# Decoder layer with a top-2 mixture of experts: rounded high parts and rests for W1 and W2 instead of W3, bias rows per tile

**Profiler page.** The page is one execution under the profiler, slowest core; times in us unless marked ns, Lnnn a source line. Parts: engine busy times, 40 slices in busy tenths (PEclk is TensorE's granted clock), DMA queues, the critical chain, the costliest instruction groups (busy, mean ns, idle before and its releaser), DMA issues.

```text
span 1502.6 us, 27935 instructions
## 1 busy us (share of the span) xinstructions
PE 1295.6 (86%) x8082; PEld 858.6 (57%) x8159; DVE 1049.4 (70%) x3195; ACT 671.8 (45%) x1771; POOL 678.0 (45%) x933
## 2 busy tenths in 40 slices
PE   4489899899899899899899898842999999999980
PEld 2266576576576576576576565442566665666650
DVE  5778767767767767767767767687566666666656
ACT  1166656656656656656656656522112112121210
POOL 2135425425425424524534524305466666666654
PEclk9689999999999999999999999965999999999995
DMA  4300000000000001001001000463132222322327
GB/s 158 99 2 15 29 29 15 29 29 15 29 30 15 29 9 35 29 2 43 29 1 43 2 1 30 163 230 120 36 49 45 46 48 43 49 43 48 47 41 227
DMA packets 58268, 74.46 MB, mean 50 GB/s; under 512 B 9104, under 2 KB 45456, under 8 KB 57776
## 3 DMA queue, kind: packets, MB, share of 16 engines
q1 hardware_dynamic: 42096, 54.21, 10.7%
q0 software_dynamic: 16064, 18.93, 7.8%
HBM read 51.06 MB, written 22.05 MB: 49 GB/s over the span
## 4 chain that ended last, share of the span: by engine, by line
PE 65%; DVE 17%; ACT 8%; issue 7%; DMA 2%; POOL 1%; SPq 0%; DVEq 0%; POOLq 0%; ACTq 0%
PE PS L700 16%; PE PS L633 10%; PE PS L723 7%; PE PS L617 7%; PE PS L544 6%; ACT arena L790 5%; PE PS L607 4%; DVE arena L987 3%; PE PS L534 2%; ACT w3L L766 2%; PE PS L479 2%; PE PS L714 2%; PE PS L505 2%; PE PS L471 2%; DVE w3H L996 1%
## 5 line engine op out<-in xcount | busy, mean ns | idle before, releaser
L1371 POOL TENSOR_SCALAR arena<-arena 128x512 f32<-128x512 f32 (+3 forms) x512 | 277.3, 546 | 414.4 <-DVE arena L992 411.1
L790 ACT ACTIVATE arena<-arena 128x512 f32<-128x512 f32 (+3 forms) x512 | 285.4, 558 | 158.4 <-DVE arena L987 154.3
L700 PE MATMUL PS<-arena 128*128 x572 | 271.3, 597 | 0.7 <-DVE arena L1240 0.7
L987 DVE CUSTOM_DVE_ANT_0 arena<-PS,cst 128x512 f32<-128x512 f32 (+3 forms) x512 | 243.6, 476 | 9.9 <-PE PS L607 9.8
L617 PE MATMUL PS<-cst,arena 128*128 128x128 f32 x1280 | 224.7, 288 | 19.1 <-ACT arena L809 10.5
L607 PE MATMUL PS<-w3L 64*128 64x512 f32 (+3 forms) x1536 | 190.2, 353 | 12.5 <-DVE arena L987 12.1
L617 PEld LDWEIGHTS PS<-cst,arena 128*128 128x128 f32 x1280 | 142.2, 143 | 101.1 <-issue 47.1
L871 ACT ACTIVATE hTH<-PS 128x512 fp32r<-128x512 f32 x71 | 42.4, 597 | 323.8 <-PE PS L714 323.8
L1410 POOL DMA_INDIRECT sum_rows<-arena,scatter_l x71 | 114.7, 1616 | 116.3 <-DVE arena L1264 110.1
L633 PE MATMUL PS<-arena 128*64 128x512 f32 (+3 forms) x1024 | 154.8, 443 | 8.9 <-DVE w3L L902 8.1
L809 ACT ACTIVATE arena<-PS 128x512 f32<-128x512 f32 (+3 forms) x256 | 110.2, 430 | 112.6 <-PE PS L617 112.6
(11 more groups left out here) (158 smaller groups left out, 2146.9 us busy)
## 6 DMA issues: line engine op xcount, KB each, us to landing
arena<-in_xT SPq DMA_DIRECT2D x8, 512.0 KB, 3.7
arena<-in_cT SPq DMA_DIRECT2D x8, 512.0 KB, 4.7
arena<-in_x SPq DMA_DIRECT2D x8, 512.0 KB, 3.9
x_rows<-arena SPq DMA_DIRECT2D x8, 512.0 KB, 3.0
sum_rows<-arena SPq DMA_DIRECT2D x8, 512.0 KB, 4.1
arena<-in_W3T SPq DMA_DIRECT2D x1, 4096.0 KB, 15.4
arena<-in_W1T SPq DMA_DIRECT2D x4, 1024.0 KB, 18.7
arena<-in_b SPq DMA_DIRECT2D x2, 2048.0 KB, 10.8
```

The source lines that it names most:

```text
L700: last = mm(PS[:, bank + h, :], xgT[:, h, k * P:(k + 1) * P], w_e[:, k * FF:(k + 1) * FF], start=k == 0, stop=k == DC - 1)
L790: A(prob[:, b, 0:n], prob[:, b, 0:n], ACT.Exp, bias=smin[:, b:b + 1], scale=-1.0, accum_out=ssum[:, b:b + 1]).then_inc(a_e, 1)
L987: V.tensor_tensor_reduce(prob[:, b, 0:n], PS[:, score_bank(r, u), 0:n], cst[:, C_MASK + SEQ - n:C_MASK + SEQ], 1.0, 3.0 * FAR, ALU.add, AL ...
L1371: G.tensor_scalar(prob[:, b, 0:n], prob[:, b, 0:n], sinv[:, b:b + 1], 1.0, ALU.mult, ALU.mult).then_inc(g_n, 1)
```

**Timings so far.**

| | before |
|---|---|
| median of 3 runs | 1507.19 us (1507.16 to 1508.12) |
| profiled execution | 1504.39 us, its span 1502.6 us |
| mean granted TensorE clock | 0.949 |
| busy: PE, PEld | 1295.6 us (86%), 858.6 us (57%) |
| busy: DVE, ACT, POOL | 1049.4 us (70%), 671.8 us (45%), 678.0 us (45%) |
| chain that ended last | PE 65%, DVE 17%, ACT 8%, issue 7%, DMA 2% |
| share of L700 (up products) in the chain | 16% |
| share of L723 (down product) in the chain | 7% |
| first and last scatter of the tile loop | start at 1064.0 and 1462.7 us |
| L1124 (rests of W3, VectorE, 8 times) | 9.07 us of the chain, from 992.3 us |
| DMA, GB/s in the tile loop | 36 to 49 in the slices of the page |
| landing of a 256 KB load (L446) | 4.1 us |

**Task.**

```python
def _moe(x, Wg, W1, b1, W2, b2, W3, b3):        # H=256, DFF=512, E=8, K=2
    xt = x.reshape(-1, Hm)                      # 4096 tokens
    topv, topi = jax.lax.top_k(xt @ Wg.T, K)
    w = jax.nn.softmax(topv, axis=-1)
    comb = jnp.einsum('tke,tk->te', jax.nn.one_hot(topi, E, dtype=x.dtype), w)
    g = jnp.einsum('th,efh->etf', xt, W1) + b1[:, None, :]
    v = jnp.einsum('th,efh->etf', xt, W2) + b2[:, None, :]
    h = jax.nn.silu(g) * v
    eo = jnp.einsum('etf,ehf->eth', h, W3) + b3[:, None, :]
    out = jnp.einsum('eth,te->th', eo, comb)
```

**Change tried.** The splitting moves from W3 to W1 and W2. ScalarE rounds all parts of W1 and W2; VectorE makes the rests of W1 where it made those of W3; GpSimd makes those of W2 (two before the last layer norm's rstd, six after). The up products become six fp32r matmuls each in place of two float32 ones; the down product becomes four float32 ones in place of twelve fp32r ones. The transposed tokens are split per tile: ScalarE copies them rounded, VectorE then subtracts; hidden_rest falls away. The memory no longer holds b1 and b2 spread over the partitions for all experts: the SyncE queue reads the tile's expert number and fetches both rows of 512, spread over 128 partitions (256 KB each), per tile. W3 is loaded last.

```diff
-        w3H, w3L = (sb(name, [P, NE * FC * DIM], F32R) for name in ("w3H", "w3L"))
-        ZH, ZL = (w3H[:, n * PAIRS * SEQ:(n + 1) * PAIRS * SEQ].rearrange("p (a b) -> p a b", b=SEQ) for n in range(2))
-        QH, QL, KH, KL = (w3L[:, n * 2 * SEQ:(n + 1) * 2 * SEQ].rearrange("p (a b) -> p a b", b=SEQ) for n in range(4))
-        wOH, wOL = (w3L[:, 8 * SEQ + n * PAIRS * DIM:8 * SEQ + (n + 1) * PAIRS * DIM].rearrange("p (a b) -> p a b", b=DIM)
+        w1H, w2H = (sb(name, [P, NE * DC * FF], F32R) for name in ("w1H", "w2H"))
...
-        hTH, hTL = (sb(name, [P, FF], F32R) for name in ("hTH", "hTL"))
-
-        ARENA = 32 * 1024
-        arena = sb("arena", [P, ARENA])
+        hT = sb("hT", [P, FF])
+
+        ARENA = 32 * 1024 + 512
+        with nc.sbuf_tensor("arena", [P, ARENA], F32) as arena:
+            pass
+        w1L, w2L = (sb(name, [P, NE * DC * FF], F32R) for name in ("w1L", "w2L"))
+        xgTH, xgTL = (sb(name, [P, 2, DIM], F32R) for name in ("xgTH", "xgTL"))
+        sb("arena_rest", [P, ARENA - 2 * NE * DC * FF - 4 * DIM])
...
-        w1_sb, w2_sb = view(1, NE * DC * FF), view(1, NE * DC * FF)
-        w3_raw = w1_sb
+        w1_raw, w2_raw = view(1, NE * DC * FF), view(1, NE * DC * FF)
         W2_EARLY = (EARLY - NE * DC * FF) // (DC * FF)
-        b1_b, b2_b, b3_b = view(1, NE * FF), view(1, NE * FF), view(1, NE * DIM)
+        xgT_space = view(1, 4 * DIM)
+        w3_sb = view(1, NE * FC * DIM)
+        b3_b = view(1, NE * DIM)
...
-        xgT = view(1, 2, DIM)
+        b1_t, b2_t = view(1, 2, FF), view(1, 2, FF)
         g_s, v_s = view(1, 2, FF), view(1, 2, FF)
-        silu_s, h_s = view(1, 2, FF), view(1, 2, FF)
...
-            sp.dma_start(w3_raw.rearrange("p (e c f) -> p e c f", e=NE, c=FC),
-                         W3T.rearrange("e (c p) f -> p e c f", p=P)).then_inc(s_w3, 16)
-
-            def load_w2(a, b):
-                sp.dma_start(w2_sb[:, a * DC * FF:b * DC * FF].rearrange("p (e c f) -> p e c f", e=b - a, c=DC),
-                             W2T[a:b].rearrange("e (c p) f -> p e c f", p=P)).then_inc(s_w12, 16)
-
-            load_w2(0, W2_EARLY)
+            def load_w(dst, w, a, b, done):
+                sp.dma_start(dst[:, a * DC * FF:b * DC * FF].rearrange("p (e c f) -> p e c f", e=b - a, c=DC),
+                             w[a:b].rearrange("e (c p) f -> p e c f", p=P)).then_inc(done, 16)
+
+            load_w(w2_raw, W2T, 0, W2_EARLY, s_w2)
+            load_w(w1_raw, W1T, 0, NE, s_w1)
             store_x2(NB - 1)
-            def load_w1(a, b):
-                sp.dma_start(w1_sb[:, a * DC * FF:b * DC * FF].rearrange("p (e c f) -> p e c f", e=b - a, c=DC),
-                             W1T[a:b].rearrange("e (c p) f -> p e c f", p=P)).then_inc(s_w12, 16)
-
-
-            sp.wait_ge(r_w3l, NE // 4)
-            load_w1(0, NE // 4)
             wait_read(sp, PRODUCTS - 2)
             wait_read(sp, PRODUCTS - 1)
             sp.wait_ge(s_x2out, 32 * NB)
-            load_w2(W2_EARLY, NE)
-            sp.dma_start(b1_b, b1.partition_broadcast(P)).then_inc(s_w12, 16)
-            sp.dma_start(b2_b, b2.partition_broadcast(P)).then_inc(s_w12, 16)
-            sp.dma_start(b3_b, b3.partition_broadcast(P)).then_inc(s_w12, 16)
-            for q in range(1, 4):
-                sp.wait_ge(r_w3l, (q + 1) * NE // 4)
-                load_w1(q * NE // 4, (q + 1) * NE // 4)
+            load_w(w2_raw, W2T, W2_EARLY, NE, s_w2end)
+            sp.dma_start(w3_sb.rearrange("p (e c f) -> p e c f", e=NE, c=FC),
+                         W3T.rearrange("e (c p) f -> p e c f", p=P)).then_inc(s_w3, 16)
+            sp.dma_start(b3_b, b3.partition_broadcast(P)).then_inc(s_w3, 16)
             sp.wait_ge(r_e, 2)
             sp.dma_start(gate_d.rearrange("(p c) o -> p (c o)", p=P), gates[:, :, :].rearrange("p j t -> p (j t)")).then_inc(s_gate, 16)
+
+            sp.wait_ge(r_tab, 1)
+            for n in range(MOE_TILES):
+                if n >= 2:
+                    sp.wait_ge(m_vb, n - 1)
+                e = sp.value_load(expert[0:1, n:n + 1], min_val=0, max_val=NE - 1)
+                sp.dma_start(b1_t[:, n % 2, :], b1[ds(e * FF, FF)].partition_broadcast(P)).then_inc(s_b[n % 2], 16)
+                sp.dma_start(b2_t[:, n % 2, :], b2[ds(e * FF, FF)].partition_broadcast(P)).then_inc(s_b[n % 2], 16)
...
-            def up(e, h, bank, w, done):
-                w_e = w[:, ds(e * (DC * FF), DC * FF)]
+            def up(e, h, bank, w_high, w_low, done):
+                wH, wL = (w[:, ds(e * (DC * FF), DC * FF)] for w in (w_high, w_low))
                 for k in range(DC):
-                    last = mm(PS[:, bank + h, :], xgT[:, h, k * P:(k + 1) * P], w_e[:, k * FF:(k + 1) * FF],
-                              start=k == 0, stop=k == DC - 1)
+                    for n, (x_part, w_part) in enumerate(((xgTH, wH), (xgTH, wL), (xgTL, wH))):
+                        last = mm(PS[:, bank + h, :], x_part[:, h, k * P:(k + 1) * P], w_part[:, k * FF:(k + 1) * FF],
+                                  start=k == 0 and n == 0, stop=k == DC - 1 and n == 2)
                 last.then_inc(done, 1)
             def up_g(e, s, nth, h):
                 pe.wait_ge(m_xs, at(s, 1, 1))
-                up(e, h, 1, w1_sb, m_g)
+                up(e, h, 1, w1H, w1L, m_g)
             def up_v(e, s, nth, h):
-                up(e, h, 3, w2_sb, m_v)
+                up(e, h, 3, w2H, w2L, m_v)
             def hiddenT(s, nth, h):
                 pe.wait_ge(m_h, at(s, 1, 1))
                 for f in range(FC):
-                    last = nc.tensor.transpose(PS[:, 5, f * P:(f + 1) * P], h_s[:, h, f * P:(f + 1) * P], ident)
+                    last = nc.tensor.transpose(PS[:, 5, f * P:(f + 1) * P], v_s[:, h, f * P:(f + 1) * P], ident)
                 last.then_inc(m_ht, 1)
             def down(e, s, nth, h, bank_read, value):
                 pe.wait_ge(bank_read, value)
-                pe.wait_ge(m_hl, at(s, 1, 1))
-                wH, wL = (w[:, ds(e * (FC * DIM), FC * DIM)] for w in (w3H, w3L))
+                pe.wait_ge(m_hs, at(s, 1, 1))
+                w_e = w3_sb[:, ds(e * (FC * DIM), FC * DIM)]
                 for f in range(FC):
-                    for n, (h_part, w_part) in enumerate(((hTH, wH), (hTH, wL), (hTL, wH))):
-                        last = mm(PS[:, 6, 0:DIM], h_part[:, f * P:(f + 1) * P], w_part[:, f * DIM:(f + 1) * DIM],
-                                  start=f == 0 and n == 0, stop=f == FC - 1 and n == 2)
+                    last = mm(PS[:, 6, 0:DIM], hT[:, f * P:(f + 1) * P], w_e[:, f * DIM:(f + 1) * DIM],
+                              start=f == 0, stop=f == FC - 1)
                 last.then_inc(m_o, 1)
             pe.wait_ge(r_tab, 1)
-            pe.wait_ge(s_w12, 16 * 9)
+            pe.wait_ge(s_w3, 16 * 2)
+            pe.wait_ge(r_w1l, NE)
+            pe.wait_ge(r_w2l, NE)
...
-            act.wait_ge(s_w3, 16)
+            def round_w1(e):
+                part = slice(e * DC * FF, (e + 1) * DC * FF)
+                A(w1H[:, part], w1_raw[:, part], ACT.Copy).then_inc(r_w1h, 1)
+
+            def round_w2(e):
+                part = slice(e * DC * FF, (e + 1) * DC * FF)
+                A(w2H[:, part], w2_raw[:, part], ACT.Copy).then_inc(r_w2h, 1)
+
+            act.wait_ge(s_w2, 16)
+            for e in range(NE // 2):
+                round_w2(e)
+            act.wait_ge(s_w1, 16)
             act.wait_ge(p7, epilogue().number("wo", TT - 1) + 1)
-            def round_w3(e):
-                part = slice(e * FC * DIM, (e + 1) * FC * DIM)
-                A(w3H[:, part], w3_raw[:, part], ACT.Copy).then_inc(r_w3h, 1)
-
             for e in range(NE // 2):
-                round_w3(e)
+                round_w1(e)
             for _, job, k in epilogue().table:
                 read(epilogue(), job, k)
                 if (job, k) == ("x2T", 0):
-                    round_w3(NE // 2)
+                    round_w1(NE // 2)
             for e in range(NE // 2 + 1, NE):
-                round_w3(e)
+                round_w1(e)
+            for e in range(NE // 2, W2_EARLY):
+                round_w2(e)
+            act.wait_ge(s_w2end, 16)
+            for e in range(W2_EARLY, NE):
+                round_w2(e)
...
+            def tokens_high(s, nth, h):
+                act.wait_ge(m_xt, at(s, 1, 1))
+                A(xgTH[:, h, :], PS[:, 0, 0:DIM], ACT.Copy).then_inc(m_xh, 1)
+
             def silu(s, nth, h):
                 act.wait_ge(m_gb, at(s, 1, 1))
-                A(silu_s[:, h, :], g_s[:, h, :], ACT.Silu).then_inc(m_si_, 1)
+                A(g_s[:, h, :], g_s[:, h, :], ACT.Silu).then_inc(m_si_, 1)
             def hidden(s, nth, h):
                 act.wait_ge(m_ht, at(s, 1, 1))
-                A(hTH[:, :], PS[:, 5, :], ACT.Copy).then_inc(m_hs, 1)
-
+                A(hT[:, :], PS[:, 5, :], ACT.Copy).then_inc(m_hs, 1)
+
+            tokens_high(*tile(0, 0))
+            tokens_high(*tile(0, 1))
             silu(*tile(0, 0))
```

(78 more changed lines are left out.)

**Effect.** New time over old: 1.082, so slower.

The changed kernel takes 1629.97 us (median of 4 runs, 1626.89 to 1635.16) against 1507.18 us before (4 runs, 1505.4 to 1508.12): ratio 1.082, 95% interval 1.079 to 1.085. It is 123 us slower, and outside the predicted range of 1464 to 1502 us.

A forecast was written before the change was run, and what follows sets the result against it. TensorE was taken to bound the tile loop: 5.0 us of work plus 0.2 to 0.25 waiting, a turn of 5.25. Saving 30 us in turns and 2 at the start, losing 8 in preparation: 1507 - 32 + 8 = 1483 us, range 1464 to 1502.

The forecast's parts named there:

- TensorE bounds the tile loop: Tile loop: TensorE's transposes, two ups and down fill a turn of 5.67 us; new TensorE work 5.0 us.
- the 0.84 us that the prediction meant to take off two turns: Tile loop: each turn was to get 0.42 us shorter, 71 x 0.42 = 30 us saved.
- An up of 1.32 us and a down of 1.72: TensorE's products: six fp32r matmuls per up, about 1.32 us; four float32 matmuls for the down, 1.72 us.
- A turn of 5.25 us: Tile loop: 5.0 us of TensorE's work plus 0.2 to 0.25 us of waiting.
- a wait of 0.25 for the split tokens: Before the down product: ScalarE and VectorE need some 2.25 us, TensorE's earlier work 1.97; wait 0.2 to 0.25 us.
- hardly over 0.23: Up product: upper bound in us for one fp32r matmul of 512 columns, from the old down's 1.58 / 12.
- The 2 us that the forecast took off for the start of the loop: Slower start of the tile loop: 2 us saved there, besides the 30 us from the turns.
- The rival: Bias rows per tile: fetch stretched from 7.6 us slack to over 11, turn past 5.8, about 1520 us; slower 0.06.
- The preparation: Ahead of the loop: GpSimd's eight subtractions slow VectorE; rests of W1 and routing lose about 8 us.

**Why the prediction was wrong.**

- **Direction and size.** It forecast 1483 us, 1464 to 1502, and 91% for faster. Measured were 1630 us, slower by 123.
- **The main cause.** The bias fetches that SyncE issues per tile cost 104 of the 123 us. In nearly every second turn they are issued 0.2 us behind GpSimd's gather of the gate rows, and then these 128 small values land after about 5.5 us instead of 2.3: all 256 records of the two fetches go over the DMA engines before the gather's first. The landing is part of a ring (rows out, scatter issue, gather issues, landing, token transposes, up, down, rows out) that in this kernel has no slack. TensorE waited 100 us in the loop, and with these waits it lost its clock (0.91 granted in the loop instead of 1.00; after a wait of 2.25 us, for one, the stretch from 1304.5 to 1307.1 us had 0.53, the level of 1.2 GHz, and an up of 1.40 us took 2.56). With the fetches left out the changed kernel took 1526 us instead of 1630; with all fetches kept but started about 0.9 us later it took 1536.
- **The step that failed: "TensorE bounds the tile loop", and with it a sum that has no term for the bias fetches.** The prediction took the chain's rows, all TensorE, and replaced its terms. It never summed the ring through GpSimd's queue. In the kernel before, from rows out to the landing is 0.8 + 1.62 + 0.30 + 0.99 + 0.30 + 2.2 = 6.2 us, and the transposes, an up, the down and the rows out add about 4.2: some 10.4 us against two turns of 11.34. The trace shows that the margin was even smaller: the gate rows landed 0.43 us in the median before the transposes that need them. That is half of the 0.84 us that the prediction meant to take off two turns (2 x 0.42). In the changed kernel the ring is 11.6 us even with no fetches (among other pieces the down product takes 2.0 instead of 1.6, the landing 2.5 instead of 2.2, and 0.5 us of issue, whose cause the trace does not name, stands ahead of the down), so the turn was 5.80 us, not 5.25. That alone cancels the gain: without the fetches the loop took 406 us against 399 before, and the kernel 1526, and with both the fetches and the gate gather gone the turn was 5.3 to 5.4 us and the kernel took 1493 us.
- **TensorE's own work was nearly right, its total by luck.** An up of 1.32 us and a down of 1.72 were forecast, and 1.39 and 1.88 measured where nothing waited. A turn of 5.25 us was forecast with a wait of 0.25 for the split tokens; 5.32 was measured without one. The products came out 0.30 us longer and the wait did not come. The forecast of an up also leaned on a reading that does not hold: 1.58 us for twelve products of 256 columns is 0.13 each, which doubled gives 0.26 for 512 columns and not "hardly over 0.23". Measured were 0.23. The 2 us that the forecast took off for the start of the loop were not there either: from the first gather to the first scatter it took 20.8 us, against 18.4 before.
- **The rival had the right actor and the wrong mechanism.** The prediction named the bias rows as the danger, by arriving too late for VectorE in 7.6 us of slack, with about 1520 us, and gave a slower kernel 6%. No wait for bias rows shows in the trace: they arrived in time. What they did was delay somebody else's transfer, and that cost 104 us.
- **Why the two parts cost more together (123 us) than alone.** With the fetches alone in the kernel before, it took 1529 us (23 more); with the new products and the preparation but no fetches 1526 (19 more). The gate gather is issued 4.0 us after the rows of the tile before are out, in both kernels (1303.14 to 1307.16 us, and 1309.43 to 1313.44). The fetch is issued 0.74 us after VectorE's biased v. Between rows out and that v lie two up products. With float32 ups this was 4.0 us, which put the fetch 0.7 us behind the gather, where it does little harm; with the shorter ups it is 3.5 us, which put it 0.2 us behind, where it does the full harm. The DMA engines' records put the border at 0.68 us: a fetch's first record moves 0.98 us behind its issue, the gather's first 1.66 us. The speed-up of the products moved the fetch across it. With the fetch moved to 1.1 us or more behind the gather and nothing else changed the kernel took 1536 us.
- **The delay hardly depends on the bytes.** With half the bytes per fetch the kernel took 1610 us (one run) and the long landings 5.0 us instead of 5.5; the number of records stayed the same, and so nearly did the time they took (3.2 us instead of 3.6). The Trainium skill, "DMA: Bandwidth & Descriptors", section "Queues, rings and completion order", says that each DMA engine goes round its queues a packet at a time. The runs agree that transfers of two queues delay each other, and do not show the packets' size. But no turn of GpSimd's queue is seen between the pair's 256 records once they are first; why not stays open.
- **The preparation was about right in size, partly wrong in place.** The prediction took 8 us for GpSimd's subtractions beside VectorE, in the rests of W1 and the routing. It was 11.1 us (4.0 in the layer norm's operations, 7.1 in the first routing operations), and with the W2 rests left out both were back at their old length and the first gather came 14.1 us earlier. The rests of W1 lost nothing. The kernel as a whole did not gain from leaving the W2 rests out (1638 us in one run), because the loop got longer by 17 us, for a reason that was not settled.

**What to carry to other kernels.**

Before pricing a faster engine, sum every ring that closes through another engine's queue, one transfer's landing included, and compare it with the turn; here the ring had 0.4 us of slack while the chain showed one engine's work alone, and making that engine faster gave nothing. A new transfer is not priced by its own deadline and its bytes alone: look at what other small transfer is in flight when it is issued, since a gather of 128 values was held up by 3 us here, and look where the phase goes once the products change length. What counts is which transfer's records reach the DMA engines first, not which was issued first. A cheap trial is to release the transfer by a later semaphore; here one semaphore was worth 94 us.

**What the runs showed of the hardware.**

- A gather of 128 gate values issued by GpSimd landed in the changed kernel after 2.2 to 2.8 us with no load of SyncE's queue near it (up to 3.5 in the kernel before) and after 4.7 to 6.6 us with a pair of 256 KB loads issued 0 to 0.6 us behind it. From 0.6 to 1.0 us behind, over all kernels, it was 2.2 to 4.3 us.
- The first record of such a gather moved 1.66 us behind its issue, the first of a load of SyncE's queue 0.98 us behind its own, both in the median. In the 27 turns with the loads 0.2 to 0.3 us behind the gather, all 256 records of the pair went before the gather's first.
- A pair of loads of 256 records took 3.6 us from first to last record with 2 KB each and 3.2 us with 1 KB each.
- The issue instruction of the gate gather on GpSimd took 0.95 us in most turns and 1.14 to 1.47 in others, with loads near it or without. Without loads, landings behind a long issue took 2.4 to 2.7 us.
- fp32r matmuls of 128x512 follow each other at 0.23 us (1.39 us for six), float32 ones at 0.86 (1.72 for two); a down product of four float32 matmuls of 256 columns took 1.88 us where nothing waited, one of twelve fp32r matmuls 1.58.
- Short VectorE operations beside a row of GpSimd subtractions of 2.3 to 2.8 us each took about as long as these: one of 0.21 us took 2.38, two of 0.44 us took 2.48 each.
